# Loads of the next batch's x moved from GpSimd's queue to SyncE's, evictions and one LoRA product placed elsewhere, and the last four tiles of a block (not two) multiplied group by group

## The chip, the cores and the metric

The kernel runs on one core of one Trainium2 chip. The metric is the time of one execution on the device, in microseconds (us). The engines are TensorE (PE), VectorE (DVE), ScalarE (ACT), GpSimd (POOL) and SyncE (SP), which only issues DMAs here.

## The reference

For two batches of 1024 tokens with 2048 features, an attention-like product and a feed-forward layer follow each other, each with a residual:

```
x = x + q(layernorm(x)) @ q(ctx)          # q: fake quantisation to 0..255 with scale and zero point
h = layernorm(x)
x = x + h @ kernel + bias + lora(h)       # lora: per-gate A_eff, B_eff and a shared pair, rank 32
```

The context is 2048 x 2048 for each batch, the feed-forward weight is 2048 x 2048 and shared by both.

## The kernel before, in words

Each batch has eight tiles of 128 tokens (`TILES`), the output columns are cut into four blocks of 512 (`NBLK`), and the 16 slices of 128 of the contraction are cut into four groups of four (`NG`, `GU`). The attention phase multiplies quantised integers in bf16 (`group1`, L1026): one matmul for each tile and slice. The feed-forward phase splits the activation y and the weight w into a high and a low half in f16 and takes three matmuls for each tile and slice (`base_group`, L1218), then two for the LoRA term (`delta`, L1232). Each tile owns one PSUM bank, so a tile's block may start when DVE has evicted that bank's last result (`bank_free`, L1021).

Nothing is scheduled by a planner: every engine runs its own list, written by hand, in order, and semaphores join the lists.

- SP loads ctx and w in pieces of 1 MB into `stage`, which has two halves. ACT converts a piece into `ring[..., 0, ...]` (`conv_ctx` L785, `conv_w` L802), DVE makes the second half of it (`w_group` L1491) or clips and recentres it (`ctx_group` L1459). A half of `stage` is free for the next load only then, and a group's place in `ring` is free when PE has used that group for the last tile (`ring_free`, `base_done`).
- For the feed-forward phase DVE normalises a tile into `xn`, ACT writes its high half to `hl` (`split_hi` L775), DVE its low half (`low2` L1533), and SP issues a DMA transpose of each (`turn_high` L360, `turn_low` L365) into `lhs`.
- The LoRA input product (`lora_in` L1239) takes a transposed A (`a_st`, loaded by `load_a` L492) and the bank of another tile.
- A *lap* is one run of the loop over blocks 1 to 3 of the feed-forward phase (`pe.Fori` L1331). In the laps of the first batch the other engines also prepare the second batch: each lap loads three tiles of x into `xn` (`load_next_x` L607, on POOL), DVE, ACT and DVE quantise them (`norm_next` L1394, `quantise_next` L759), ACT stores them to DRAM and counts `q_rows`, and the next load into `xn` waits for that count. DVE also takes the peak of the next weight block from staged pieces between two tiles (`max_of_w` L1689), POOL reduces it over the partitions, and `product_scale` (L1721) makes the scale, without which ACT can't convert the next weights.
- At the change of batch SP issues the transposes of the second batch's tiles (`turn_next` L439). Tile t may overwrite its columns of `lhs` when PE has finished the first batch's last block for that tile (`base_done`). SP's list there: two loads of ctx, tiles 0 to 4, the third load of ctx, tile 5, the fourth load, tiles 6 and 7 (L499 to L509).

A *tail* is the last tiles of a block taken group by group: group 0 for every tail tile, then group 1, and so on. It frees a group's place in `ring` before the block ends. Before, a tail of two tiles stands at the end of the last attention block (L1154) and of the laps (`last_bases` L1183); the last block of the second batch has none.

Of the kernel before, what the change touches and what calls it, by code (L numbers as in the profile page):

```python
# [29 lines left out]
def build(nc, x, ctx_in, par, w, bias, lora_a, lora_b, lora_as, lora_bs, out):  # L30
    NBATCH, TOK, D = x.shape
    KT = D // P
    TILES = TOK // P
# [27 lines left out]
    with ExitStack() as es:  # L61
# [119 lines left out]
        evicted = sem("evicted")  # L181
        x_in = [sem(f"x_in{n}") for n in range(TILES)]
# [168 lines left out]
        def _(sp):  # L351
# [126 lines left out]

            def load_b(b, j, h):

                i = half_b(b, j, h)
                sp.wait_ge(converted, grp_b(b, j, h) - 1)
                g0 = b * GPB + 2 * h
                cols = bass.ds(j * NW, NW)
                for half in range(2):
                    p0 = half * R2
                    sp.dma_start(stage[p0:p0 + RANK, i % 2, 0:2, :],
                                 bg_scratch[:, g0:g0 + 2, cols]).then_inc(stage_in[i % 2], 16)
                    sp.dma_start(stage[p0 + RANK:p0 + R2, i % 2, 0:2, :],
                                 lora_bs[:, cols].unsqueeze(1).to_broadcast([RANK, 2, NW])).then_inc(stage_in[i % 2], 16)  # L490
# [8 lines left out]
            for b in range(NBATCH):  # L499
                if b:  # L500
                    load_ctx(b, 0, [0, 1])
                    for t in range(5):
                        turn_next(b, t)
# [32 lines left out]
                load_b(b, 1, 1)  # L536
                with sp.Fori(2, NBLK) as j:
                    if b == 0:
                        w_peaks_block(j)
                    w_block(b, j)  # L540
                    load_b(b, j, 0)
                    load_b(b, j, 1)

# [12 lines left out]
        def _(pool):  # L556
# [49 lines left out]

            def load_next_x(b, t):  # L607

                pool.wait_ge(q_rows, t + SUMS * b)
                pool.sem_inc(go, 1)  # L610
                pool.dma_start(xn[:, :], x_tile[b][bass.ds(t, 1), :, :].rearrange("a p d -> p (a d)")).then_inc(x_in[0], 16)
# [66 lines left out]
            for b in range(NBATCH):  # L678
# [26 lines left out]
                if b + 1 < NBATCH:  # L705

                    pool.wait_ge(y_lo, TILES * (b + 1))
                with pool.Fori(1, NBLK - 1) as j:
                    if b + 1 < NBATCH:
                        load_next_x(b + 1, LNB * (j - 1))  # L710
                    add_bias(b, j, j + blk2(b, 0), True)
                    next_bias(j, j + blk2(b, 0))
                    if b + 1 < NBATCH:
                        for i in range(1, LNB):
                            load_next_x(b + 1, LNB * (j - 1) + i)
# [5 lines left out]
                if b + 1 < NBATCH:  # L721
                    load_next_x(b + 1, LNL)
                add_bias(b, NBLK - 1, blk2(b, NBLK - 1), True)
                if b + 1 < NBATCH:
                    for t in range(LNL + 1, TILES):
                        load_next_x(b + 1, t)
# [292 lines left out]
        def _(pe):  # L1019
# [132 lines left out]
            def first_by_tile(b, j):  # L1152

                tail = 2 if j == NBLK - 1 else 0  # L1154
# [28 lines left out]
            def last_bases(k):  # L1183

                for t in (TILES - 2, TILES - 1):
                    bank_free(k, t)
                for g in range(NG):
                    for t in (TILES - 2, TILES - 1):
# [62 lines left out]
            for b in range(NBATCH):  # L1251
# [16 lines left out]
                def base0_pair():  # L1268
# [17 lines left out]
                    for t in range(2):  # L1286
                        rest_group(t, 2)
                    pe.wait_ge(converted, grp_w(b, 0, 3) + 1)
# [17 lines left out]
                lora_in(b, 0)  # L1306
# [24 lines left out]
                with pe.Fori(1, NBLK if b + 1 < NBATCH else NBLK - 1) as j:  # L1331
                    tiles_of(j, range(TILES - 2))
                    delta(TILES - 4)
                    delta(TILES - 3)
                    last_bases(j + blk(b, 1, 0))
                    delta(TILES - 2)
                    delta(TILES - 1)
# [6 lines left out]
        def _(dve):  # L1344
# [49 lines left out]
            def norm_next(b, t, lap=None):  # L1394

                dve.wait_ge(x_in[0], t * 16 + 16 * (1 + 1))
# [385 lines left out]
            for b in range(NBATCH):  # L1782
# [26 lines left out]
                evict1(b, j, 2)  # L1809
                norm2(b, 1)  # L1810
                evict1(b, j, 3)
# [3 lines left out]
                evict1(b, j, 4)  # L1815
                evict1(b, j, 5)
                evict1(b, j, 6)
                evict1(b, j, 7)
# [40 lines left out]
                with dve.Fori(1, NBLK - 1) as j:  # L1859
# [11 lines left out]
                    for t in range(5):  # L1871
# [3 lines left out]
                    for t in range(5, TILES):  # L1875
# [5 lines left out]
                if b + 1 < NBATCH:  # L1881
# [3 lines left out]
                    for t in range(6):  # L1885
# [3 lines left out]
                    for t in range(6, TILES):  # L1889
# [46 lines left out]
```

## Time and profile before

| | us |
|---|---|
| three runs | 1040.86, 1041.74, 1045.02 (median 1041.74) |
| the profiled execution, time | 1042.47 |
| its span in the profile | 1040.9 |
| PE busy | 992.6 (95%) |
| DVE, ACT, POOL busy | 539.1, 296.1, 216.1 |
| mean granted TensorE clock | 0.994 |

PE is busy nearly throughout. Its matmuls overlap and the profile models their ends: a row of one matmul shows 0.38 us, though the next starts sooner. So what is to be found is idle time of PE, and the views that show it are the waits of PE and its timeline, where a row ends with the idle time before it and who released it. A row of a DMA issue on SP or POOL (SPq, POOLq) shows how long the issue took on that engine; the time to landing is in the view of the DMA issues.

### The profile page before, as it was taken

How to read it: one execution, taken by the hardware profiler on the slowest of the kernel's cores; microseconds unless marked ns; L12 is line 12 of the kernel's file. 1: busy time of each engine (PE TensorE's matmuls, PEld its weight loads, DVE VectorE, ACT ScalarE, POOL GpSimd, SP SyncE). 2: the span in 40 equal slices, each digit the busy share in tenths (PEclk: the TensorE clock that was granted, in tenths of full speed). 3: DMA queues.
4: the chain of work that ended last, by engine and by line, in shares of the span. 5: the costliest groups of instructions: out<-in, count | busy, mean ns of one | idle time of the engine just before them, and what ended most of it. 6: DMA issues, size and time to landing. Idle time of an engine off the chain costs nothing.

```text
span 1040.9 us, 11977 instructions
## 1 busy us (share of the span) xinstructions
PE 992.6 (95%) x4640; PEld 460.9 (44%) x4663; DVE 539.1 (52%) x757; ACT 296.1 (28%) x213; POOL 216.1 (21%) x231
## 2 busy tenths in 40 slices
PE   2899999899999989999999999989999999999997
PEld 1343444355544434444444444444554444444443
DVE  7775868888554565454413865869442033015001
ACT  4663422364131142132214531255230021012000
POOL 3001100020115015013311643311105005005000
PEclk9999999999999999999999999999999999999999
DMA  8889971788764245446699852569934025004001
GB/s 364 295 247 366 392 295 29 171 163 194 192 223 162 111 167 177 173 146 207 252 261 284 322 198 84 108 145 165 224 118 162 31 101 161 20 33 149 11 31 40
DMA packets 140138, 181.48 MB, mean 174 GB/s; under 512 B 112704, under 2 KB 112960, under 8 KB 127552
## 3 DMA queue, kind: packets, MB, share of 16 engines
q1 hardware_dynamic: 125472, 118.51, 39.6%
q0 software_dynamic: 13472, 58.20, 15.7%
q10 hardware_dynamic: 1152, 4.19, 1.0%
q8 instruction: 27, 0.44, 0.2%
q14 instruction: 15, 0.12, 0.0%
HBM read 124.26 MB, written 29.36 MB: 148 GB/s over the span
## 4 chain that ended last, share of the span: by engine, by line
PE 62%; DVE 13%; DMA 8%; ACT 6%; issue 6%; POOL 3%; SPq 0%; DVEq 0%; POOLq 0%; ACTq 0%
PE psum L1029 17%; PE psum L1224 13%; PE psum L1226 13%; PE psum L1225 13%; DMA xn<-in_x 3%; DMA stage<-in_w 3%; POOL x L655 2%; DVE ring L1495 2%; PE psum L1247 2%; DVE hl L1541 2%; ACT ring L807 1%; DMA lhs<-in_lora_b 1%; PE psum L1091 1%; DVE stats L1521 1%; DVE stats L1406 1%
## 5 line engine op out<-in xcount | busy, mean ns | idle before, releaser
L1224 PE MATMUL psum<-ring,lhs 128*128 128x512 f16 x1000 | 379.6, 380 | 8.4 <-DVE ring L1495 7.3
L1226 PE MATMUL psum<-ring,lhs 128*128 128x512 f16 x1000 | 379.8, 380 | 0.0
L1225 PE MATMUL psum<-ring,lhs 128*128 128x512 f16 x1000 | 379.7, 380 | 0.0
L1029 PE MATMUL psum<-ring,lhs 128*128 128x512 bf16 x1002 | 226.8, 382 | 4.5 <-DVE ring L1461 2.0
L1029 PEld LDWEIGHTS psum<-ring,lhs 128*128 128x128 bf16 x1024 | 100.4, 98 | 126.5 <-issue 5.1
L1224 PEld LDWEIGHTS psum<-ring,lhs 128*128 128x128 f16 x1000 | 98.0, 98 | 129.1 <-DVE ring L1495 10.4
L1226 PEld LDWEIGHTS psum<-ring,lhs 128*128 128x128 f16 x1000 | 98.0, 98 | 118.4 <-issue 0.6
L1225 PEld LDWEIGHTS psum<-ring,lhs 128*128 128x128 f16 x1000 | 98.0, 98 | 116.7 <-issue 0.8
L1548 DVE SCALAR_TENSOR_TENSOR x<-psum,sc,x 128x512 f32 (+1 forms) x63 | 44.6, 746 | 194.0 <-PE psum L1236 193.2
L655 POOL TENSOR_TENSOR x<-x,bias_sb 128x512 f32<-128x512 f32 (+1 forms) x64 | 94.0, 1492 | 153.0 <-ACT x L938 123.9
L807 ACT ACTIVATE ring<-stage,sc 128x2048 f16<-128x2048 f32 x32 | 63.6, 1999 | 198.0 <-PE psum L1226 137.5
L1495 DVE SCALAR_TENSOR_TENSOR ring<-stage,sc,ring 128x2048 f16<-128x2048 f32 x32 | 75.0, 2349 | 64.2 <-ACT ring L807 60.8
L795 ACT ACTIVATE ring<-stage,pats_sb,sc 128x2048 int16<-128x2048 f32 x30 | 62.5, 2091 | 88.8 <-DMA stage<-in_ctx_in 47.3
L674 POOL DMA_DIRECT2D out<-x x48 | 26.4, 551 | 236.8 <-DVE x L1548 221.8
L1509 DVE SCALAR_TENSOR_TENSOR x<-psum,sc,x 128x512 f32<-128x512 f32 x64 | 45.3, 743 | 28.4 <-PE psum L1029 12.8
L629 POOL TENSOR_TENSOR x<-x,bias_sb 128x512 f32<-128x512 f32 x32 | 47.3, 1512 | 41.4 <-ACT bias_sb L934 41.4
L1461 DVE TENSOR_SCALAR ring<-ring 128x2048 bf16<-128x2048 int16 x30 | 23.6, 787 | 41.7 <-ACT ring L795 41.5
L1379 DVE BATCH_NORM_STATS2 stats<-xn 128x6 f32<-128x512 f32 x32 | 19.8, 680 | 48.7 <-DMA xn<-in_x 48.6
L783 ACT ACTIVATE hl<-xn 128x2048 f16<-128x2048 f32 x16 | 30.5, 1909 | 44.5 <-DVE xn L1531 42.1
L1541 DVE TENSOR_TENSOR hl<-xn,hl 128x2048 f16<-128x2048 f32 x16 | 36.9, 2304 | 9.1 <-ACT hl L783 8.6
L1501 DVE SCALAR_TENSOR_TENSOR b_st<-stage,sc,b_st 64x1024 f16<-64x1024 f32 x16 | 23.6, 1484 | 33.8 <-ACT b_st L814 33.7
L732 POOL DMA_DIRECT2D out<-x x14 | 7.7, 547 | 121.5 <-DVE x L1548 121.1
(174 smaller groups left out, 684.9 us busy)
## 6 DMA issues: line engine op xcount, KB each, us to landing
stage<-in_w SPq DMA_DIRECT2D x38, 1024.0 KB, 7.1
stage<-in_ctx_in SPq DMA_DIRECT2D x30, 1024.0 KB, 7.5
out<-x POOLq DMA_DIRECT2D x62, 256.0 KB, 3.5
x<-in_x POOLq DMA_DIRECT2D x8, 1024.0 KB, 11.8
xn<-in_x POOLq DMA_DIRECT2D x8, 1024.0 KB, 8.0
x<-in_x POOLq DMA_DIRECT2D x4, 2048.0 KB, 14.9
lhs<-in_lora_a POOLq DMA_DIRECT2D x4, 1024.0 KB, 10.0
lhs<-in_lora_b SPq DMA_DIRECT2D x4, 1024.0 KB, 10.2
```

Source lines behind the costliest of these rows:

```text
L629: pool.tensor_tensor(v, v, bias_sb[:, :], ALU.add).then_inc(with_col, 1)
L655: pool.tensor_tensor(v, v, bias_sb[:, :], ALU.add).then_inc(biased, 1)
L795: act.activation(ring_i[:, g, j % 2, :, :], stage[:, i % 2, :, :], ACT.Relu, bias=Z2, scale=IS2).then_inc(act_conv, 1)
L807: act.activation(ring[:, g, 0, :, :], stage[:, i % 2, :, :], ACT.Copy, scale=of_block(CW0, j)).then_inc(act_conv, 1)
L1029: last = pe.matmul(psum[:, t, :], lhs_q[:, k, t * P:(t + 1) * P], ring_q[:, g, j % 2, u, :], start=(k == 0), stop=(k == KT - 1 and not by_pe))
L1224: pe.matmul(psum[:, t, :], hi, ring[:, g, 0, u, :], start=(kk == 0), stop=False)
L1225: pe.matmul(psum[:, t, :], hi, ring[:, g, 1, u, :], start=False, stop=False)
L1226: last = pe.matmul(psum[:, t, :], lo, ring[:, g, 0, u, :], start=False, stop=False)
L1495: dve.scalar_tensor_tensor(out=ring[:, g, 1, :, :], in0=stage[:, half_w(b, g), :, :], scalar=of_block(CW0, j), in1=ring[:, g, 0, :, :], op ...
L1509: dve.scalar_tensor_tensor(out=v, in0=psum[:, t, :], scalar=S12, in1=v, op0=ALU.mult, op1=ALU.add).then_inc(evicted, 1)
L1541: dve.tensor_tensor(hl[:, 1, :], xn[:, :], hl[:, 0, :], ALU.subtract).then_inc(y_lo, 1)
L1548: dve.scalar_tensor_tensor(out=v, in0=psum[:, t, :], scalar=of_block(INVS0, j), in1=v, op0=ALU.mult, op1=ALU.add).then_inc(evicted, 1)
```

## The change

1. `load_next_x` moves from POOL's list to SP's. In a lap SP now issues the first tile ahead of the two pieces for the peaks, and the second and third between the weight pieces 1 and 2. Tile 6 comes behind the laps, tile 7 behind the first two ctx loads of the second batch. A semaphore of its own (`x_next`) counts them.
2. The tail is four tiles long, in the last attention block and in the laps.
3. `lora_in(b, 0)` stands between the third and the fourth weight group of the first two tiles, and no longer behind them.
4. DVE evicts tiles 2 to 7 of the last attention block behind the second weight group, in one run; in the laps it evicts four tiles ahead of the weight (or ctx) groups and four behind, and not five and three (or six and two).

```diff
@@ SP
+            def load_next_x(b, t):
+
+                sp.wait_ge(q_rows, t + SUMS * b)
+                if not isinstance(t, int):
+                    sp.sem_inc(go_sp, 1)
+                sp.dma_start(xn[:, :], x_tile[b][bass.ds(t, 1), :, :].rearrange("a p d -> p (a d)")).then_inc(x_next, 16)
...
                 if b:
                     load_ctx(b, 0, [0, 1])
+                    for t in range(LNL + 1, TILES):
+                        load_next_x(b, t)
                     for t in range(5):
                         turn_next(b, t)
...
+                if b + 1 < NBATCH:
+                    sp.wait_ge(y_lo, TILES * (b + 1))
                 with sp.Fori(2, NBLK) as j:
                     if b == 0:
+                        load_next_x(b + 1, LNB * (j - 2))
                         w_peaks_block(j)
-                    w_block(b, j)
+                        w_block(b, j, [0, 1])
+                        for i in range(1, LNB):
+                            load_next_x(b + 1, LNB * (j - 2) + i)
+                        w_block(b, j, [2, 3])
+                    else:
+                        w_block(b, j)
                     load_b(b, j, 0)
                     load_b(b, j, 1)
+                if b + 1 < NBATCH:
+                    load_next_x(b + 1, LNL)
@@ POOL
                 with pool.Fori(1, NBLK - 1) as j:
-                    if b + 1 < NBATCH:
-                        load_next_x(b + 1, LNB * (j - 1))
                     add_bias(b, j, j + blk2(b, 0), True)
                     next_bias(j, j + blk2(b, 0))
-                    if b + 1 < NBATCH:
-                        for i in range(1, LNB):
-                            load_next_x(b + 1, LNB * (j - 1) + i)
...
@@ PE
-                tail = 2 if j == NBLK - 1 else 0
+                tail = 4 if j == NBLK - 1 else 0
...
             def last_bases(k):
-                for t in (TILES - 2, TILES - 1):
+                for t in range(TILES - 4, TILES):
                     bank_free(k, t)
                 for g in range(NG):
-                    for t in (TILES - 2, TILES - 1):
+                    for t in range(TILES - 4, TILES):
                         base_group(t, g)
...
                     for t in range(2):
                         rest_group(t, 2)
+                    lora_in(b, 0)
                     pe.wait_ge(converted, grp_w(b, 0, 3) + 1)
...
                 base0_pair()
-                lora_in(b, 0)
...
-                    tiles_of(j, range(TILES - 2))
-                    delta(TILES - 4)
-                    delta(TILES - 3)
+                    tiles_of(j, range(TILES - 4))
+                    delta(TILES - 6)
+                    delta(TILES - 5)
                     last_bases(j + blk(b, 1, 0))
-                    delta(TILES - 2)
-                    delta(TILES - 1)
+                    for t in range(TILES - 4, TILES):
+                        delta(t)
@@ DVE
                 low2(b, 0)
-                evict1(b, j, 2)
                 norm2(b, 1)
-                evict1(b, j, 3)
                 w_group(b, 0, 0)
                 low2(b, 1)
                 w_group(b, 0, 1)
-                evict1(b, j, 4)
...
+                for t in range(2, TILES):
+                    evict1(b, j, t)
...
-                    for t in range(5):
+                    for t in range(4):
                         evict2(b, j, t)
                     for g in range(NG - 1):
                         w_group(b, j + 1, g)
-                    for t in range(5, TILES):
+                    for t in range(4, TILES):
                         evict2(b, j, t)
```

How the lists of three engines change, in the places that the prediction speaks of (the line numbers of the changed kernel differ by one to twenty).

SP in a lap of the first batch, before: the first two weight pieces, the next two, and the loads of the LoRA B pieces (`bg_scratch`).

```order
L465 REGISTER_ALU [waits converted]
L465 DMA stage<-in_w 128x2048
L461 REGISTER_ALU
L465 ISA [waits converted]
L465 DMA stage<-in_w 128x2048
L461 REGISTER_ALU
L465 DMA stage<-in_w 128x2048 [waits converted]
L461 REGISTER_ALU
L465 DMA stage<-in_w 128x2048 [waits converted]
```

The same place in the changed list:

```order
L466 DMA stage<-in_w 128x2048
L482 REGISTER_ALU
L485 ISA [waits q_rows]
L485 DMA xn<-in_x 128x2048
L482 REGISTER_ALU
L485 ISA [waits q_rows]
L485 DMA xn<-in_x 128x2048
L462 REGISTER_ALU
L466 DMA stage<-in_w 128x2048 [waits converted]
L462 REGISTER_ALU
L466 DMA stage<-in_w 128x2048 [waits converted]
```

Two loads of x, each behind a wait for `q_rows`, now stand ahead of the last two weight pieces.

DVE at the end of the second batch's attention, before: from the low half of tile 0 (L1541) to that of tile 1; L1509 is an eviction, L1531 the normalisation of tile 1, L1495 the second half of a weight group.

```order
L1541 TENSOR_TENSOR hl<-xn,hl 128x2048
L1509 SCALAR_TENSOR_TENSOR x<-psum,sc,x 128x512
L1389 RECIPROCAL sc<-sc 128x1
L1390 TENSOR_SCALAR sc<-sc 128x1
L1391 TENSOR_SCALAR sc<-sc 128x1
L1392 TENSOR_SCALAR sc<-sc 128x1
L1531 TENSOR_SCALAR xn<-x,sc 128x2048
L1509 SCALAR_TENSOR_TENSOR x<-psum,sc,x 128x512
L1495 SCALAR_TENSOR_TENSOR ring<-stage,sc,ring 128x2048
L1541 TENSOR_TENSOR hl<-xn,hl 128x2048
L1495 SCALAR_TENSOR_TENSOR ring<-stage,sc,ring 128x2048
L1509 SCALAR_TENSOR_TENSOR x<-psum,sc,x 128x512 x4
```

The changed list from the same instruction on:

```order
L1542 TENSOR_TENSOR hl<-xn,hl 128x2048
L1390 RECIPROCAL sc<-sc 128x1
L1391 TENSOR_SCALAR sc<-sc 128x1
L1392 TENSOR_SCALAR sc<-sc 128x1
L1393 TENSOR_SCALAR sc<-sc 128x1
L1532 TENSOR_SCALAR xn<-x,sc 128x2048
L1496 SCALAR_TENSOR_TENSOR ring<-stage,sc,ring 128x2048
L1542 TENSOR_TENSOR hl<-xn,hl 128x2048
L1496 SCALAR_TENSOR_TENSOR ring<-stage,sc,ring 128x2048
L1510 SCALAR_TENSOR_TENSOR x<-psum,sc,x 128x512 x6
```

Two evictions have left the way to the first weight group; all six stand behind the second.

PE in the first block of the feed-forward phase, before: the third weight group of two tiles (its high part L1204, its rest L1210), then the fourth group (L1224).

```order
L1204 MATMUL psum<-ring,lhs 128x512 [waits act_conv]
L1204 MATMUL psum<-ring,lhs 128x512 x15
L1210 MATMUL psum<-ring,lhs 128x512 [waits converted]
L1210 MATMUL psum<-ring,lhs 128x512 x7
L1224 MATMUL psum<-ring,lhs 128x512 [waits converted]
```

The changed list there; L1248 is the LoRA product.

```order
L1205 MATMUL psum<-ring,lhs 128x512 [waits act_conv]
L1205 MATMUL psum<-ring,lhs 128x512 x15
L1211 MATMUL psum<-ring,lhs 128x512 [waits converted]
L1211 MATMUL psum<-ring,lhs 128x512 x7
L1248 MATMUL psum<-lhs,ap_st 128x256 [waits evicted,a_in]
L1248 MATMUL psum<-lhs,ap_st 128x256 x31
L1225 MATMUL psum<-ring,lhs 128x512 [waits converted]
```

The 32 matmuls of the product stood behind the fourth group's 24 before; now they are ahead of the wait for it.

## Rows read from the trace of the kernel before

**Rows 1.** Waits of PE: who was waited for; us in total, times, longest.

```profile
PE psum L1224 <- DVE ring L1495: 7.3, 5, 2.6
PE psum L1204 <- ACT ring L807: 2.4, 2, 1.3
```

**Rows 2.** PE's timeline, second batch's change from attention to feed-forward: start, duration, [idle before].

```profile
681.85 3.63 PE L1204 MATMUL psum<-ring,lhs 128*128 128x512 f16 x16 [1.29 <-ACT ring L807]
...
688.70 0.39 PE L1224 MATMUL psum<-ring,lhs 128*128 128x512 f16 x1 [1.50 <-DVE ring L1495]
...
708.41 0.38 PE L1224 MATMUL psum<-ring,lhs 128*128 128x512 f16 x1 [0.50 <-issue]
```

**Rows 3.** DVE's timeline, the same change in the first and the second batch.

```profile
182.50 0.74 DVE L1509 SCALAR_TENSOR_TENSOR x<-psum,sc,x 128x512 f32<-128x512 f32 x1
183.17 2.34 DVE L1495 SCALAR_TENSOR_TENSOR ring<-stage,sc,ring 128x2048 f16<-128x2048 f32 x1
...
664.66 2.35 DVE L1495 SCALAR_TENSOR_TENSOR ring<-stage,sc,ring 128x2048 f16<-128x2048 f32 x1 [2.97 <-PE psum L1029]
666.93 2.28 DVE L1541 TENSOR_TENSOR hl<-xn,hl 128x2048 f16<-128x2048 f32 x1
```

**Rows 4.** SP's timeline there, second batch: transposes of tile 1, load of a_st.

```profile
663.88 1.79 SPq L363 DMA_TRANSPOSE lhs<-hl  x1
...
672.80 9.28 SPq L497 DMA_TRANSPOSE ap_st<-a_scratch  x1
```

**Rows 5.** DMA issues, 672.7 to 673: count, median us from issue to landing.

```profile
ap_st<-a_scratch SPq DMA_TRANSPOSE x1, 11.3
```

**Rows 6.** PE's timeline at the start of the first batch's blocks 2 and 3.

```profile
387.35 0.39 PE L1224 MATMUL psum<-ring,lhs 128*128 128x512 f16 x1 [2.61 <-DVE ring L1495]
...
479.63 0.39 PE L1224 MATMUL psum<-ring,lhs 128*128 128x512 f16 x1 [1.48 <-DVE ring L1495]
```

**Rows 7.** Windows of PE: stretch, length, busy (count), granted clock, DMA share, GB/s.

```profile
387.50:391.00 3.50, 3.50 (x10) 0.52 0.54 166
```

**Rows 8.** DVE's timeline: the first statistics of a next tile of x.

```profile
316.55 2.47 DVE L1379 BATCH_NORM_STATS2 stats<-xn 128x6 f32<-128x512 f32 x4 [8.77 <-DMA xn<-in_x]
```

**Rows 9.** POOL's timeline in the first lap.

```profile
304.95 0.54 POOL L611 DMA_DIRECT2D xn<-in_x  x1 [0.39 <-issue]
316.01 11.82 POOL L655 TENSOR_TENSOR x<-x,bias_sb 128x512 f32 x8 [10.53 <-issue]
```

**Rows 10.** SP's timeline: the last issue ahead of the laps.

```profile
302.10 0.43 SPq L489 DMA_DIRECT2D stage<-in_lora_bs  x1
```

**Rows 11.** Landing of loads of x: the page's median, and that of 304.95.

```profile
xn<-in_x POOLq DMA_DIRECT2D x8, 1024.0 KB, 8.0
...
xn<-in_x POOLq DMA_DIRECT2D x1, 1024.0 KB, 11.6
```

**Rows 12.** SP's timeline at the change of batch.

```profile
506.39 12.16 SPq L446 DMA_TRANSPOSE lhs<-q_scratch  x1
...
535.24 2.44 SPq L446 DMA_TRANSPOSE lhs<-q_scratch  x1
...
544.96 0.33 SPq L386 DMA_DIRECT2D stage<-in_ctx_in  x1
545.39 4.62 SPq L446 DMA_TRANSPOSE lhs<-q_scratch  x1
550.15 0.48 SPq L386 DMA_DIRECT2D stage<-in_ctx_in  x1
```

**Rows 13.** Landing of ctx loads: that of 550.15, and the page's median.

```profile
stage<-in_ctx_in SPq DMA_DIRECT2D x1, 1024.0 KB, 5.1
...
stage<-in_ctx_in SPq DMA_DIRECT2D x30, 1024.0 KB, 7.5
```

**Rows 14.** ACT's and DVE's timelines: conversion of the fourth ctx group.

```profile
557.60 2.09 ACT L795 ACTIVATE ring<-stage,pats_sb,sc 128x2048 int16<-128x2048 f32 x1 [3.09 <-PE psum L1226]
...
559.73 0.69 DVE L1461 TENSOR_SCALAR ring<-ring 128x2048 bf16<-128x2048 int16 x1 [3.23 <-ACT ring L795]
```

More of the change, by code:

```diff
@@ L181, in build @@
         evicted = sem("evicted")
+        x_next = sem("x_next")
         x_in = [sem(f"x_in{n}") for n in range(TILES)]
@@ L605, in store_a_part @@
                                a_part[c].rearrange("p (q i) -> p q i", q=NQ // 2)).then_inc(ag_dram[c], 16)
[L607 to L611, printed above, removed]
             def largest(n, src, dst):
@@ L704, in _ @@
                 store(b, 0, blk(b, 1, 0))
-                if b + 1 < NBATCH:
-                    pool.wait_ge(y_lo, TILES * (b + 1))
                 with pool.Fori(1, NBLK - 1) as j:
-                    if b + 1 < NBATCH:
-                        load_next_x(b + 1, LNB * (j - 1))
                     add_bias(b, j, j + blk2(b, 0), True)
                     next_bias(j, j + blk2(b, 0))
-                    if b + 1 < NBATCH:
-                        for i in range(1, LNB):
-                            load_next_x(b + 1, LNB * (j - 1) + i)
                     if b == 0:
@@ L720, in _ @@
                     store(b, j, j + blk(b, 1, 0))
-                if b + 1 < NBATCH:
-                    load_next_x(b + 1, LNL)
                 add_bias(b, NBLK - 1, blk2(b, NBLK - 1), True)
-                if b + 1 < NBATCH:
-                    for t in range(LNL + 1, TILES):
-                        load_next_x(b + 1, t)
                 if b + 1 < NBATCH:
@@ L1394, in norm_next @@
             def norm_next(b, t, lap=None):
-                dve.wait_ge(x_in[0], t * 16 + 16 * (1 + 1))
+                dve.wait_ge(x_next, t * 16 + 16)
                 statistics([xn[:, c * NW:(c + 1) * NW] for c in range(NBLK)], lap)
@@ L1814, in _ @@
                 w_group(b, 0, 1)
-                evict1(b, j, 4)
-                evict1(b, j, 5)
-                evict1(b, j, 6)
-                evict1(b, j, 7)
+                for t in range(2, TILES):
+                    evict1(b, j, t)
                 stats2(b, 2)
@@ L1884, in _ @@
                         norm_next(b + 1, t)
-                    for t in range(6):
+                    for t in range(4):
                         evict2(b, NBLK - 1, t)
@@ L1888, in _ @@
                         ctx_group(b + 1, 0, g)
-                    for t in range(6, TILES):
+                    for t in range(4, TILES):
                         evict2(b, NBLK - 1, t)
```

## The prediction, made blind

> **What bounds the kernel now.** I read PE's waits first, then its timeline around each of them, then the lists of the engines named there. PE works 95% of the span, and behind the first 100 us it waits in few places. Five times it waits for the second half of a weight group (7.3 us), twice for ACT's half of one (2.4 us) [rows 1]; twice each means once in each batch. The pace is 0.217 us a matmul: 16 take 3.63 us of which the last row is 0.38 [rows 2]. Idle time is counted from a modelled end 0.38 behind a start, so a wait really costs 0.16 more than its row shows. Three kinds of place matter.
>
> *From attention to feed-forward.* In the second batch PE waits 1.29 for ACT's third group, 1.50 for the fourth, 0.50 for the transposes of tile 3 [rows 2]. That last one is the point: behind it PE can be no earlier than the chain of DVE, ACT and SP which makes tile 3.
>
> *The laps of the first batch.* At 387.35 PE waits 2.61 (2.77 really) for block 2's third group, at 479.63 1.48 (1.64) for block 3's fourth [rows 6]. Behind the first wait the granted clock of the next 3.5 us is 0.52, about the lower of its two levels, 1.2 and not 2.4 GHz [rows 7]: 3.5 x 0.48 = 1.68 us more. For waits of 1.66 us or less I take no such price, and block 3's is put in at 1.64 alone.
>
> *The change of batch*, where PE does not wait now: the last ctx group is ready at 559.73 + 0.69, just in time [rows 14].
>
> **The change part by part.**
>
> *Attention's end: tail, evictions, LoRA product.* Two evictions leave the way to the first weight group; one holds DVE for 183.17 - 182.50 = 0.67 [rows 3], so 1.3 us. In the second batch that group also waited 2.97 for PE to free its place (at 664.66) [rows 3]; with a tail of 64 matmuls and not 32 the place is free after 16 of the 64, which is 48 x 0.217 = 10.4 us ahead of the end of attention and not 24 x 0.217 = 5.2. So the wait goes. What is late next is the high half of tile 1: SP gets it at 663.88 [rows 4], and DVE starts the low half at 666.93 [rows 3]. The chain behind can move up by at most 3.0 us. I take 3.0 there. In the first batch no such wait is shown: 1.3 us from the two evictions, at most 3.0 as in the other batch.
>
> The LoRA product is 32 matmuls of half the columns, some 3.5 us of PE time that only move. In its new place it covers the wait for the fourth group (1.66). It needs its A: issued at 672.80, landed 11.3 later at 684.1 [rows 4, 5]; as PE comes to the product at about 687 now and load and PE move up together, 3 us are to spare. The sum stays bounded by tile 3's chain, so these places give **-1.3 and -3.0, together -4.3**. Bounds: nothing (last rival but one) to -6.0.
>
> The six evictions behind the second group take 6 x 0.67 = 4.0 us, and bank 7, which the product needs, is free long before 684.
>
> *x loads on SP.* In a lap the weights wait for the scale, the scale for the third tile's normalisation, and the three tiles go through `xn` one by one. POOL issues the first load at 304.95, beside the peak pieces; it lands 11.6 later [rows 9, 11] and DVE starts at 316.55 [rows 8]. SP is free at 302.53 [rows 10] and now issues x ahead of those pieces. Nearest price: the median 8.0 [rows 11]. Landing is 310.5, 6.0 earlier; with 11.6 it is 314.1, 2.4 earlier. Second and third load wait for the tile before them as now. So the chain to block 2's third group moves up 6.0 (at least 2.4) where 2.77 is needed. The wait of 2.77, the slow clock of 1.68 and the 1.64 of block 3 go: **-6.1** (with 2.4, -5.7). The weight pieces 2 and 3 now queue behind SP's wait for the second tile, which costs nothing: they need their half of `stage`, free only behind the scale. POOL, which stood idle for 10.53 behind its load [rows 9], gets free for the bias sums; only evictions wait for those, later.
>
> The Trainium skill (DMA: Bandwidth & Descriptors, Issuing engines are not separate DMA queues) says that DMAs from all issuing engines share the same 16 DMA engines and that another issuer saves only time on the sequencer. The rows agree in so far as POOL's loads land in 8.0 and SP's ctx loads in 7.5 [rows 11, 13]; by that rule alone the move would be worth 0 and the sum 6.1 higher (second rival).
>
> *Tail and evictions in the laps.* The earlier freeing of `ring` is covered by the chain above, so it brings nothing by itself. The fourth group of a block now waits behind four evictions: 4 x 0.67 + 2.35 = 5.0 us from the block's start, and PE needs it after 36 matmuls, 7.8 us. Cover 2.8 us; what is later than that counts fully.
>
> *The change of batch: the tail of the last lap.* Here it costs. SP may overwrite tile 4's columns only when PE has done that tile. In a tail of two tiles 4 and 5 are done early; in a tail of four each is done in the last group: behind tile 4 come 3 x 12 matmuls and 8 of the LoRA term, 44 x 0.217 = 9.5 us. With E for the end of the block: tile 4's transpose is issued at E - 9.5, takes 2.44 as at 535.24 [rows 12], and only behind it stands the third ctx load, at E - 7.0. It lands 5.1 later [rows 13]; ACT 2.09 and DVE 0.69 [rows 14] make it ready at E + 0.9, and PE wants it at E + 8 x 0.217 = 1.7: no wait. The fourth load stood 550.15 - 544.96 = 5.19 behind the third, with a transpose of 4.62 between them [rows 12], the same order as now: E - 1.8. It lands at E + 3.3 and is ready at E + 6.1. PE wants it at E + 12 x 0.217 = 2.6. **PE waits 3.5 us, and as that is more than 2.77, the slow clock comes with it: +1.7; together +5.2.** Below: the second transpose takes 2.44 too, a wait of 1.3 without the slow clock. Above: the first takes 4.62 and both loads land in 7.5 [rows 13], 2.2 + 2.4 more for the third group (a wait of 3.8), and 4.6 more for the fourth (8.1 in all), with the clock 9.8. I take the middle value since its order of issues is that of rows 12.
>
> The Trainium skill (TensorE: Matmul & The Clock Gate, Part 1: The HAM clock gate) holds that half rate is the default and activity has to release it. The 0.52 agrees; without it the new wait would cost 3.5 and the sum be 1.7 lower.
>
> *Sum:* -4.3 - 6.1 + 5.2 = -5.2 us. The profiled execution took 1042.47 (span 1040.9), so 1037.3 for one like it; it lies 0.7 over the median 1041.74 of the three runs, so as a median **1036.5**.
>
> **Rivals.**
>
> 1. *The change of batch stays cheap* (transpose issued in 2.44): -4.3 - 6.1 + 1.3 = -9.1, 1032.6. For it: the one at 535.24 took that. Against it: the one behind a ctx load took 4.62 [rows 12]. Chance 0.17.
> 2. *The laps gain nothing*: the x chain is bound by transfers that share the DMA engines, whoever issues them: -4.3 + 5.2 = +0.9, 1042.6. For it: the load took 11.6 beside two weight pieces. Against it: x now goes first. Chance 0.11.
> 3. *The attention ends gain nothing*, as ACT or a transpose holds tile 3 where it is: -6.1 + 5.2 = -0.9, 1040.8. For it: DVE's chain there has several partners; against it: the 2.97 of waiting for PE. Chance 0.14.
> 4. *Slower*: at the change of batch both transposes take what the one at 506.39 took, 12.16 [rows 12], since the DMA engines are still full of the residual's loads, which POOL, freed of x, issues earlier. The third group is then ready at E - 9.5 + 12.3 + 5.1 + 2.8 = E + 10.7, a wait of 9.0; the fourth load goes at E + 15.5, is ready at E + 23.4 and wanted at E + 11.6, 11.8 more; with the clock twice 24.2. -10.4 + 24.2 = +13.8, 1055.5. It decides from the point where the place costs over 15.6. Against it: those loads are earlier, thus over by then. Chance 0.06.
>
> **How the numbers follow.** The forecast has 0.52. A measurement of this kernel can tell about 0.5% from no change: 5.2 us, so faster is below 1036.5 and slower above 1046.9. The forecast lies on the lower bound, so its chance goes half to each side: faster 0.26 + 0.17 = 0.43, same 0.26 + 0.11 + 0.14 = 0.51, slower 0.06. The range is 1031.5 to 1043.0: it takes in rivals 1 to 3 and most of the bounds, and leaves out rival 4 and the largest price of the batch change.
>
> **What would show it.** Right: no wait of PE at the third group of block 2 nor the fourth of block 3, and no clock under 0.9 there; the waits of 1.3 and 1.5 at both attention ends gone, with a wait for tile 3's transposes of 1 to 2 us left; at the change of batch a new wait of about 3.5 us for the fourth ctx group, the load issued behind tile 5's transpose, then a granted clock near one half. Wrong: no such wait there, or weight groups of the laps as late as now.

## Result and the profile after

| | before | after |
|---|---|---|
| median (lowest to highest), us | 1043.01 (1040.86 to 1045.02), 8 runs | 1038.91 (1037.19 to 1040.49), 8 runs |
| ratio, 95% interval | | 0.9962 [0.9949, 0.9975] |
| the profiled execution, time (span) | 1042.47 (1040.9) | 1037.85 (1036.3) |

The changed kernel is 0.4% faster, within the half per cent that the prediction called no change; the forecast was 1036.5. To see where the time went, cut PE's timeline at the first matmul of each part. Every kernel of this study is in the table, so that an edit can be seen to act in its own part alone. Lengths are in us, and the last column is the median of the runs. Starts are rounded to a tenth before they are subtracted, so a length can be 0.1 off. The changed kernel, e1, e2 and e3 have the same lists in the first part and show 105.8 to 106.9 there: in that column a difference under about 1 us says nothing by itself.

| kernel | batch 0: end of attention to block 1 | batch 0: blocks 1 to 3 | batch 1: attention | batch 1: end of attention to block 1 | median |
|---|---|---|---|---|---|
| before | 105.5 | 265.8 | 111.2 | 104.5 | 1043.01 |
| after | 106.0 | 260.0 | 116.8 | 100.3 | 1038.91 |
| e1_ctx_first | 105.8 | 259.7 | 111.1 | 100.3 | 1032.28 |
| e2_lap_tail2 | 106.9 | 260.1 | 111.2 | 100.3 | 1033.10 |
| e3_x_on_pool | 106.3 | 267.4 | 117.0 | 100.3 | 1045.35 |
| e4_att_end_back | 105.4 | 259.9 | 117.2 | 104.4 | 1042.06 |
| e5_bias_late | 104.1 | 259.4 | 111.3 | 100.3 | 1030.39 |
| e6_split3_first | 103.8 | 259.7 | 111.4 | 100.3 | 1030.50 |
| e7_att_tail2 | 105.6 | 259.6 | 111.4 | 106.4 | 1038.03 |
| e8_evict_order | 105.2 | 259.7 | 111.4 | 100.3 | 1032.39 |
| e9_lora_back | 106.8 | 260.4 | 111.4 | 100.3 | 1033.05 |
| e10_ctx_bias_split | 100.9 | 259.6 | 111.4 | 100.3 | 1027.81 |
| e11_before_tail4 | 105.8 | 265.7 | 111.4 | 100.3 | 1038.73 |
| e12_before_bias_late | 104.3 | 268.4 | 111.1 | 101.8 | 1039.11 |

From before to after: the part ahead of the first column is 0.6 shorter (187.1 to 186.5), then +0.5, -5.8, +5.6 and -4.2, and from block 1 of the second batch to PE's last matmul it is 258.8 in both. That is -4.5 of the 4.6 by which the profiled executions differ. So the change gains 10 us in two places and gives 5.6 of them back at the change of batch.

PE's waits in the changed kernel (who was waited for; us in total, times, longest), those ahead of the first 100 us left out:

```profile
PE psum L1030 <- DVE ring L1462: 5.9, 3, 4.0
...
PE psum L1225 <- issue: 2.1, 1, 2.1
...
PE psum L1205 <- ACT ring L808: 1.2, 1, 1.2
PE psum L1217 <- DMA lhs<-hl: 1.1, 1, 1.1
...
PE psum L1248 <- DVE x L1549: 0.6, 1, 0.6
PE psum L1225 <- DVE ring L1496: 0.6, 1, 0.6
```

The 7.3 us in five waits for second halves of weights [rows 1] are down to one wait of 0.6, at the start of block 1 (last line). What is new is the 4.0 in the first line: the attention product L1030 waits for a group of ctx (the other two of its waits lie in the first 100 us). PE's timeline there, and windows of PE around it (stretch, length, then PE, PEld, DVE, ACT, POOL busy, granted clock, DMA share, GB/s):

```profile
552.48 2.54 PE L1030 MATMUL psum<-ring,lhs 128*128 128x512 bf16 x11
558.99 4.29 PE L1030 MATMUL psum<-ring,lhs 128*128 128x512 bf16 x12 [3.97 <-DVE ring L1462]
```

```profile
555.50:559.00 3.50, 0.01 (x1) 0.02 (x2) 0.73 (x2) 2.09 (x1) 0.00 (x0) 0.96 0.97 202
559.00:562.50 3.50, 3.50 (x10) 1.30 (x11) 3.43 (x5) 0.00 (x0) 0.17 (x1) 0.55 1.04 275
562.50:566.00 3.50, 3.50 (x18) 1.61 (x17) 1.71 (x4) 0.93 (x1) 2.00 (x4) 1.00 0.99 360
```

PE stops behind three of tile 0's four groups and waits 3.97, really 4.13. Over the next 3.5 us the granted clock is 0.55, near the lower of its two levels (3.5 x 0.45 = 1.6 us more), and 1.00 in the 3.5 us after that. SP's timeline shows why the group is late, and ACT's and DVE's what it still had to pass:

```profile
545.10 0.53 SPq L387 DMA_DIRECT2D stage<-in_ctx_in  x1
545.72 4.71 SPq L447 DMA_TRANSPOSE lhs<-q_scratch  x1
550.53 0.53 SPq L387 DMA_DIRECT2D stage<-in_ctx_in  x1
```

```profile
556.11 2.09 ACT L796 ACTIVATE ring<-stage,pats_sb,sc 128x2048 int16<-128x2048 f32 x1 [3.29 <-DMA stage<-in_ctx_in]
```

```profile
558.24 0.69 DVE L1462 TENSOR_SCALAR ring<-ring 128x2048 bf16<-128x2048 int16 x1 [3.43 <-ACT ring L796]
```

The fourth load is issued at 550.53, behind a transpose of 4.71, and lands 556.11 - 550.53 = 5.6 later; ACT and DVE add 2.82.

In the first batch's attention end the SP rows did move, but the landings did not. Landings there (issues of one short stretch: count, KB, us from issue to landing), before, of the low half of tile 1 (issued at 187.73) and the third weight piece (191.30):

```profile
lhs<-hl SPq DMA_TRANSPOSE x1, 7.0
...
stage<-in_w SPq DMA_DIRECT2D x1, 1024.0 KB, 6.0
```

After, the same two, issued at 186.01 and 187.95, and the bias of 256 KB issued by POOL at 186.93:

```profile
lhs<-hl SPq DMA_TRANSPOSE x1, 8.5
...
stage<-in_w SPq DMA_DIRECT2D x1, 1024.0 KB, 9.2
...
bias_sb<-in_bias POOLq DMA_DIRECT2D x1, 256.0 KB, 8.1
```

187.73 + 7.0 = 194.7 became 186.01 + 8.5 = 194.5, and 191.30 + 6.0 = 197.3 became 187.95 + 9.2 = 197.2. Issues 1.7 and 3.4 us earlier landed 0.2 and 0.1 earlier. Tile 3, which PE takes behind the LoRA product, starts where it did. Its first matmul, before and after:

```profile
226.14 0.38 PE L1224 MATMUL psum<-ring,lhs 128*128 128x512 f16 x1 [0.52 <-issue]
```

```profile
225.95 0.38 PE L1225 MATMUL psum<-ring,lhs 128*128 128x512 f16 x1 [2.15 <-issue]
```

The product took in the 1.50 that PE waited for the fourth weight group in this batch too, and the wait ahead of tile 3 grew by 1.63 instead.

### The profile page after: what moved, and what is told of

Same layout as the page of the kernel before. It is cut to its first block, busy times and chain, and to the rows that moved or that the text cites. A ratio compares the mean times of both kernels' runs of the same rounds, so it can differ in the third digit from the quotient of the medians.

```text
span 1036.3 us, 11977 instructions
## 1 busy us (share of the span) xinstructions
PE 990.3 (96%) x4640; PEld 460.8 (44%) x4663; DVE 537.8 (52%) x757; ACT 296.1 (29%) x213; POOL 209.0 (20%) x223
## 4 chain that ended last, share of the span: by engine, by line
PE 79%; DVE 10%; ACT 5%; DMA 4%; issue 2%; SPq 1%; POOL 0%; DVEq 0%; ACTq 0%; POOLq 0%
PE psum L1225 18%; PE psum L1227 18%; PE psum L1226 18%; PE psum L1030 17%; PE psum L1248 2%; DMA stage<-in_ctx_in 2%; DMA stage<-in_w 1%; DVE ring L1496 1%; DVE hl L1542 1%; PE psum L1092 1%; PE psum L1237 1%; PE psum L1236 1%; DVE stats L1522 1%; DVE stats L1407 1%; ACT ring L796 1%
## 5 line engine op out<-in xcount | busy, mean ns | idle before, releaser
L1030 PE MATMUL psum<-ring,lhs 128*128 128x512 bf16 x1002 | 228.4, 384 | 8.5 <-DVE ring L1462 5.9
L1030 PEld LDWEIGHTS psum<-ring,lhs 128*128 128x128 bf16 x1024 | 100.8, 99 | 132.1 <-DVE ring L1462 7.6
L1226 PEld LDWEIGHTS psum<-ring,lhs 128*128 128x128 f16 x1000 | 97.9, 98 | 117.0
L669 POOL TENSOR_TENSOR x<-x,bias_sb 128x512 f32<-128x512 f32 (+1 forms) x64 | 91.5, 1453 | 144.9 <-ACT x L939 118.5
L796 ACT ACTIVATE ring<-stage,pats_sb,sc 128x2048 int16<-128x2048 f32 x30 | 62.7, 2092 | 104.5 <-DMA stage<-in_ctx_in 75.7
```

The costliest lines, as they stand in the source:

```text
L669: pool.tensor_tensor(v, v, bias_sb[:, :], ALU.add).then_inc(biased, 1)
L796: act.activation(ring_i[:, g, j % 2, :, :], stage[:, i % 2, :, :], ACT.Relu, bias=Z2, scale=IS2).then_inc(act_conv, 1)
L1030: last = pe.matmul(psum[:, t, :], lhs_q[:, k, t * P:(t + 1) * P], ring_q[:, g, j % 2, u, :], start=(k == 0), stop=(k == KT - 1 and not by_pe))
L1226: pe.matmul(psum[:, t, :], hi, ring[:, g, 1, u, :], start=False, stop=False)
```

## Experiments

Each ratio is against runs of the kernel before on the same chip; the lengths of parts are in the table above.

**The change of batch: ctx loads first.** In SP's list:

```diff
-                    for t in range(5):
+                    for t in range(4):
                         turn_next(b, t)
-                    load_ctx(b, 0, [2])
-                    turn_next(b, 5)
-                    load_ctx(b, 0, [3])
-                    turn_next(b, 6)
-                    turn_next(b, 7)
+                    load_ctx(b, 0, [2, 3])
+                    for t in range(4, TILES):
+                        turn_next(b, t)
```

> Changed kernel, but SP issues the third and fourth load of the second batch's ctx before the transpose of tile 4 instead of behind tiles 4 and 5. Theory: TensorE's wait of 4 us at the change of batch, and the 3.5 us at a granted clock of 0.55 behind it, are there because these two loads stand behind transposes that wait for the first batch's tiles 4 and 5. Then both go, the stretch from the start of the second batch's attention to its end falls from 116.8 to about 111.2 us, and the time from 1038.9 to about 1033.3 us. Rival: the fourth group's place in the ring comes free only with the last tile of the block, so its conversion is late whatever SP does; then a wait of 1 us or more stays there with the slow clock behind it, and the time falls by under 2 us.

1032.28 us, 0.9898 [0.9879, 0.9918]; the second batch's attention takes 111.1. SP's timeline and the window from the start of that attention:

```profile
532.46 1.24 SPq L387 DMA_DIRECT2D stage<-in_ctx_in  x2
543.40 1.93 SPq L447 DMA_TRANSPOSE lhs<-q_scratch  x1
```

```profile
552.90:556.40 3.50, 3.50 (x17) 1.61 (x17) 2.98 (x5) 0.39 (x1) 0.00 (x0) 1.00 1.05 228
```

The loads go 12.6 and about 17 us sooner, the transpose of tile 4 still waits for PE until 543.40, and PE works through at full clock. The theory holds, and the rival falls: the place in the ring is free in time.

**The tail in the laps.** `last_bases` and the laps' loop back to two tiles, VectorE's evictions in the laps back to five and three, six and two; of the edit, the first lines:

```diff
-                for t in range(TILES - 4, TILES):
+                for t in range(TILES - 2, TILES):
                     bank_free(k, t)
```

> Changed kernel, but the tails in the laps of the feed-forward are two tiles again (with VectorE's evictions placed as before), and the loads of x stay on SP. Theory: what the laps gained (5.8 us) is due to the loads of x alone and stays, and what the change of batch lost (5.6 us) is due to the tail of four and goes: about 1033.3 us. Rival: the laps gained by the tail of four, since it frees the places in the ring earlier; then the waits in the laps come back (4 us of waits and the slow clock behind them), the change of batch gains as much, and the time stays at 1038 to 1040 us.

1033.10, 0.9908 [0.9888, 0.9927]. The laps stay at 260.1 and the attention is back at 111.2. So the tail of four in the laps, with the place of VectorE's evictions that was undone beside it, brings nothing there, and it is what makes tiles 4 and 5 late for SP.

**The loads of x back on GpSimd.** In POOL's list, with the same lines out of SP's:

```diff
+                    if b + 1 < NBATCH:
+                        load_next_x(b + 1, LNB * (j - 1))
                     add_bias(b, j, j + blk2(b, 0), True)
                     next_bias(j, j + blk2(b, 0))
+                    if b + 1 < NBATCH:
+                        for i in range(1, LNB):
+                            load_next_x(b + 1, LNB * (j - 1) + i)
```

> Changed kernel, but the loads of the next batch's x are on GpSimd's queue again; tails, evictions and the LoRA product stay as changed. Theory: the waits of TensorE in blocks 2 and 3 of the first batch's feed-forward come back with their slow clock, block 1 to the end of the laps takes 5 to 6 us more, and the change of batch stays as it is: about 1044.5 us. Rival: the tail of four covers late weights by itself, so the laps stay without waits: about 1039 us.

1045.35, 1.0025 [1.0014, 1.0037]. The laps take 267.4, 7.4 more than after. PE's timeline at block 2's start, and the window behind:

```profile
388.37 0.39 PE L1225 MATMUL psum<-ring,lhs 128*128 128x512 f16 x1 [3.01 <-DVE ring L1496]
...
393.27 0.39 PE L1225 MATMUL psum<-ring,lhs 128*128 128x512 f16 x1 [2.13 <-DVE ring L1496]
```

```profile
393.30:396.80 3.50, 3.50 (x10) 1.34 (x11) 1.28 (x1) 1.14 (x1) 0.41 (x1) 0.57 0.92 286
```

The waits return, and the slow clock behind the second of them. The tail of four doesn't cover them: the loss is 1.6 over the 265.8 of before. DVE's first statistics of a next tile show the chain's start, in the changed kernel and in this one (316.55 before [rows 8]):

```profile
311.93 1.29 DVE L1380 BATCH_NORM_STATS2 stats<-xn 128x6 f32<-128x512 f32 x2 [3.08 <-DMA xn<-in_x]
```

```profile
317.64 2.47 DVE L1380 BATCH_NORM_STATS2 stats<-xn 128x6 f32<-128x512 f32 x4 [8.84 <-DMA xn<-in_x]
```

The lead of 4.6 us over the kernel before stays the same to the statistics of the third tile (359.98 before, 355.35 after) and to ACT's first conversion for block 2 (372.62 and 367.98), and POOL's reduction of the peaks starts ahead of that conversion by 9.5 and 10.0 us (363.11 and 357.95). So in this lap it is the place of the first load that counts; neither the place of the other two nor POOL's free time adds to it.

**The end of the attention phase as before.** Tail, evictions and LoRA product in their old places; of the edit, the tail:

```diff
-                tail = 4 if j == NBLK - 1 else 0
+                tail = 2 if j == NBLK - 1 else 0
```

> Changed kernel, but the end of the attention phase is as before in all three points (tail of two tiles, VectorE's evictions 2 and 3 between the steps of tiles 0 and 1, the first LoRA product behind the first pair of tiles). Theory: the second batch's attention end loses its 4.2 us and the first batch's loses nothing, since there the earlier issue was given back by transposes and weights that landed later: about 1043 us. Rival one: the first batch's end loses the 1.3 us that were forecast for it too: 1044.5 us. Rival two: the second batch gained by the loads' new place and not by these three edits: 1039 us.

1042.06, 0.9995 [0.9984, 1.0006]. The second batch loses 4.1, the first nothing (105.4). So the loss of 1.3 that the forecast stands for is not there.

**The three edits of that place apart.** Each is the kernel of e1_ctx_first with one of the three undone, and the last is the kernel before with the tail alone. The tail is two again:

```diff
-                tail = 4 if j == NBLK - 1 else 0
+                tail = 2 if j == NBLK - 1 else 0
```

> The kernel of e1_ctx_first, but the last attention block has a tail of two tiles again, while VectorE's evictions and the LoRA product stay as changed. Theory: the tail of four frees the first groups' places in the ring sooner (by 5 us for the first), so that the conversions of the weights, VectorE's second halves and the low half of tile 1 come early; without it the second batch loses most of its 4.1 us: 1035.5 to 1036.5 us. Rival: the evictions' place did it, and the tail alone is worth under 1 us: 1032 to 1033.3 us.

1038.03, 0.9961 [0.9947, 0.9975]: the second batch loses 6.1, more than the 3.2 to 4.2 of the expectation. DVE's timeline, in this kernel and in the changed one, at the first weight group:

```profile
658.47 2.35 DVE L1494 SCALAR_TENSOR_TENSOR ring<-stage,sc,ring 128x2048 f16<-128x2048 f32 x1 [4.24 <-PE psum L1028]
```

```profile
660.06 2.34 DVE L1496 SCALAR_TENSOR_TENSOR ring<-stage,sc,ring 128x2048 f16<-128x2048 f32 x1
```

With a tail of two DVE waits 4.24 for PE to free the place; with four there is no wait, and the group starts 669.3 - 660.06 = 9.2 us ahead of the feed-forward phase and not 663.4 - 658.47 = 4.9. This kernel is worse than the one before (106.4 against 104.5), and by the trace that is the clock. With the product in its new place the waits of 1.50 and 0.50 [rows 2] become one of 2.17 ahead of tile 3, at 702.34, and tile 3 starts as late as before (39.0 and 38.8 us behind the first feed-forward matmul). Behind that wait the granted clock is 0.55, which costs the 1.6 us (3.5 x 0.45) that the expectation lacked:

```profile
702.30:705.80 3.50, 3.46 (x9) 1.28 (x10) 3.39 (x5) 2.10 (x2) 0.83 (x1) 0.55 1.00 149
```

VectorE's evictions 2 and 3 back between the steps of tiles 0 and 1:

```diff
                 low2(b, 0)
+                evict1(b, j, 2)
                 norm2(b, 1)
+                evict1(b, j, 3)
                 w_group(b, 0, 0)
...
```

> The kernel of e1_ctx_first, but VectorE's evictions of tiles 2 and 3 stand between the steps of tiles 0 and 1 again, while the tail of four and the LoRA product stay. Theory: with a tail of four these two tiles are done long before, so the evictions cost VectorE only their 0.7 us each and the second batch loses 0 to 1.4 us: 1032.3 to 1033.7 us. Rival: the evictions' place was the gain, and the second batch loses 3 to 4 us: 1035.5 to 1036.5 us.

1032.39, 0.9912 [0.9897, 0.9927]: nothing, in either batch. In the first one the low half is issued at 187.79 and the piece at 191.18, as in the kernel before, and they land 6.9 and 5.8 later:

```profile
lhs<-hl SPq DMA_TRANSPOSE x1, 6.9
...
stage<-in_w SPq DMA_DIRECT2D x1, 1024.0 KB, 5.8
```

187.79 + 6.9 = 194.7 and 191.18 + 5.8 = 197.0 once more. So the evictions' place moves the issues, and the landings stay.

The LoRA product back behind the first pair of tiles:

```diff
                         rest_group(t, 2)
-                    lora_in(b, 0)
...
                 base0_pair()
+                lora_in(b, 0)
```

> The kernel of e1_ctx_first, but the first LoRA product stands behind the first pair of tiles again. Theory: its new place covers a wait for the fourth group of weights (1.5 to 2 us) in the first batch alone, since in the second VectorE has made that group 2 us before TensorE wants it; and in the first batch tile 3 is waited for afterwards in any case, which takes the same time in again: 1032.3 to 1032.9 us. Rival: the place is worth its cover in each batch: 1034 to 1036 us.

1033.05, 0.9908 [0.9888, 0.9928]: the second batch has no wait without the product's cover, as expected; the first is 1.0 longer in the profile, and the median lies between the two expectations. The trace sides with the theory. The 1.0 lies ahead of the product, where PE waits 1.85 for the low half of tile 1 (0.76 in e1_ctx_first); behind that, 1.50 for the fourth group and 0.41 for tile 3 stand against 2.19 for tile 3 there. So by these two traces the product's place is worth nothing in the first batch.

The tail of four alone, on the kernel before:

```diff
-                tail = 2 if j == NBLK - 1 else 0
+                tail = 4 if j == NBLK - 1 else 0
```

> The kernel before, with one edit alone: the last attention block's tail is four tiles. Theory: the tail is the whole gain of the second batch's attention end, with no eviction and no product moved: 4 us less there, 0 to 0.5 us less in the first batch, 1038 to 1039 us beside 1042.5 us. Rival: VectorE's evictions have to move with it: under 2 us less, 1040.5 us or more.

1038.73, 0.9959 [0.9943, 0.9975]. The tail alone gives the second batch its 100.3, the whole gain, and the first batch nothing (105.8).

**What holds the first batch's attention end.** Both edits go on e1_ctx_first. The bias later:

```diff
+                pool.wait_ge(act_conv, act_w(b, 0, 2) + 1)
                 pool.wait_ge(psum_full, (blk(b, 0, NBLK - 1) + 1) * TILES)
```

> The kernel of e1_ctx_first, and in both batches GpSimd's load of the first bias waits until ScalarE has converted the third piece of weights. Theory: the first batch's attention end kept its waits since the low half of tile 1 and the third piece of weights share the DMA engines with this load of 256 KB. Then the low half lands about 1 us sooner, the piece 1 to 1.5 us sooner, TensorE's waits there (0.76 and 1.29 us in e1_ctx_first) shrink by 1 to 2 us, and the time goes to 1030.5 to 1031.5 us. Rival: the two transposes and the 2 MB of weights limit themselves; then both land as before and the time stays at 1032.3 us.

1030.39, 0.9892 [0.9875, 0.9909]. Landings of the two transfers in e1_ctx_first (issued at 186.92 and 188.84):

```profile
lhs<-hl SPq DMA_TRANSPOSE x1, 8.3
...
stage<-in_w SPq DMA_DIRECT2D x1, 1024.0 KB, 9.1
```

and without the bias beside them (186.47 and 188.44):

```profile
lhs<-hl SPq DMA_TRANSPOSE x1, 4.9
...
stage<-in_w SPq DMA_DIRECT2D x1, 1024.0 KB, 6.5
```

They land 3.8 and 3.0 us sooner, where about 1 and 1 to 1.5 were expected. PE's wait for tile 3 stays (1.96), and here the slow clock follows it, with 0.64 in the first 3.5 us and 0.88 in the next (3.5 x 0.36 + 3.5 x 0.12 = 1.7 us more):

```profile
223.60:227.10 3.50, 3.44 (x11) 1.35 (x12) 3.37 (x6) 2.10 (x2) 0.73 (x1) 0.64 0.96 179
```

The intervals of this run and of the next overlap that of e1_ctx_first; what shows their gain is the landings and the waits.

The split of tile 3 ahead of two row terms:

```diff
                 row_term(0)
+                split_hi(b, 3)
                 row_term(1)
+                root(b, 1, 4)
                 row_term(2)
-                norm2_rows(3)
+                row_term(3)
```

> The kernel of e1_ctx_first, and ScalarE splits off the high half of tile 3 before it adds the row terms of tiles 1 and 2, not behind them. Theory: TensorE's wait ahead of tile 3 (2.19 us in the first batch) is there because ScalarE's list holds three row terms of 1.9 us ahead of that split, not because of the loads; the split then starts 3 us sooner, the wait goes, and the time falls by about 2 us, to 1030 us. Rival: the weights or VectorE's list bound tile 3, or tile 4 is late instead: 1032.3 us.

1030.50, 0.9890 [0.9873, 0.9907]. ACT's timeline in the changed kernel, three row terms and the split:

```profile
211.42 5.77 ACT L939 ACTIVATE x<-x,sc 128x2048 f32<-128x2048 f32 x3
217.10 1.89 ACT L784 ACTIVATE hl<-xn 128x2048 f16<-128x2048 f32 x1
```

and in this one, with the split behind one of them:

```profile
211.94 1.99 ACT L937 ACTIVATE x<-x,sc 128x2048 f32<-128x2048 f32 x1
214.40 1.91 ACT L782 ACTIVATE hl<-xn 128x2048 f16<-128x2048 f32 x1 [0.47 <-DVE xn L1532]
```

PE's wait of 2.15 ahead of tile 3 is gone. Both together:

> The kernel of e1_ctx_first with both the late load of the bias (e5_bias_late) and the early split of tile 3 (e6_split3_first). Theory: the two remove different waits of the first batch's attention end (tile 1 and the third piece of weights; tile 3), so their gains of 1.9 and 1.8 us mostly add: 1028.5 to 1029 us. Rival: both only bring tile 3's low half sooner and overlap: 1030.3 us.

1027.81, 0.9857 [0.9837, 0.9878], the fastest kernel here. The first batch's end takes 100.9, nearly the second's 100.3. That is 4.9 less than in e1_ctx_first, where the two apart gave 1.7 and 2.0: without the wait for tile 3 the slow clock that e5_bias_late had behind it is gone too. So the expectation of 1028.5 to 1029 was too high. Of PE's waits in this part one line is left:

```profile
PE psum L1249 <- DVE x L1550: 0.4, 1, 0.4
```

**Whether the bias explains the missed 1.3.** The kernel before, with the late bias alone (the line of e5_bias_late's diff):

> The kernel before, with one edit alone: the late load of the bias of e5_bias_late. Question: does the load of the bias cost the first batch's attention end anything without the change's earlier issues? Theory: it meets the low half of tile 1 there too (that took 7.0 us to land), but the weights go out 3.4 us later than in the changed kernel and are free of it; so under 0.7 us is gained, and it is the change that put the weights beside the bias: 1042 us or more beside 1042.5 us. Rival: the load of the bias cost the same 1.9 us before: 1040.5 us; then it doesn't tell why the earlier issue brought nothing.

1039.11, 0.9965 [0.9951, 0.9979]. The theory falls: the bias cost the kernel before as well, 1.2 in the first batch and 2.7 in the second, by the parts. In the first, the low half's issue takes 1.76 on SP and not 3.52, so the weight piece goes out at 189.47 and not at 191.30. (Its laps are 2.6 longer in the table: in the profiled execution, the longest of the five with 1040.92, PE waits 6.8 there for second halves of weights, where the kernel before waits 4.3. Why is not known.) With it out of the way in both, the first batch's end is 104.3 without the change's edits and 104.1 with them, so they would bring 0.2 there, less than the spread of that column. Tile 3 does start 1.0 sooner with them (36.7 us behind the start of the part, and 37.7 without), but the wait ahead of it is 1.96 and not 0.39, and the slow clock follows only there (0.64 against 1.00).

## Why the prediction was right or wrong

**Laps, -6.1: measured -5.8.** The waits and the slow clock of blocks 2 and 3 are gone as forecast, and e3_x_on_pool brings them back by putting the loads back. The chain started 316.55 - 311.93 = 4.6 us sooner, not 6.0: the load went out at 303.21 and landed in 8.7, where 302.53 and 8.0 were taken. That is still over the 2.77 needed. The tail of four brought nothing in the laps, as said (e2_lap_tail2).

The rule that the DMA engines are shared whoever issues (the Trainium skill, DMA: Bandwidth & Descriptors, Issuing engines are not separate DMA queues) would have made this move worth 0. It was worth 5.8; what counted was the place of the first load in the order of issues, ahead of the pieces for the peaks. Of the 4.6 us, 1.7 are the earlier issue (304.95 to 303.21) and 2.9 the landing (11.6 to 8.7).

**Change of batch, +5.2: measured +5.6.** The wait was forecast at 3.5, with 1.7 of slow clock, and came at 4.13 with 1.6. The load was issued 552.48 - 550.53 = 1.95 ahead of the second batch's start (1.8 forecast) and landed in 5.6 (5.1 taken). The mechanism, a tail that makes SP's transposes late and with them the loads queued behind, is shown from both sides, by e1_ctx_first (the order) and e2_lap_tail2 (the tail). The Trainium skill (TensorE: Matmul & The Clock Gate, Part 1: The HAM clock gate) has the full clock depend on activity: the trace agrees, with 0.55 in the 3.5 us behind the wait, 1.00 in the next 3.5, and 1.00 at the same place in e1_ctx_first, which has no wait.

**Second batch's attention end, -3.0: measured -4.2.** The right mechanism, under-sized. The place in the ring came free as worked out, and e11_before_tail4 shows that the tail is all of it. I had bounded the chain by 3.0, the time from SP's high half to DVE's low half. But SP's low half went out at 665.45, 3.8 us sooner (3.5 counted from the end of attention), and also ahead of the bias (issued at 670.19); it landed in 4.4 and not in 7.6. So the wait for tile 3, which I left standing, went too.

**First batch's attention end, -1.3: measured +0.5 behind a start 0.6 earlier, so nothing that stands out of the spread.** This is the step that failed: "1.3 us from the two evictions". e8_evict_order shows that their place is worth nothing: it moves SP's issues and not the landings. The end was held by two other things, the load of the bias beside the transposes and weights, and ACT's three row terms ahead of tile 3's split; e5_bias_late, e6_split3_first and e10_ctx_bias_split take 1.7, 2.0 and 4.9 out of it. I had named tile 3's chain as the bound and yet let the sum gain what was ahead of it, and tile 3 started at 225.95 where it had started at 226.14. The forecast that the waits for weights go at both ends was thus wrong for the first: 1.2 for ACT's third group is left there, 1.1 for the low half of tile 1, and 2.15 for tile 3.

The misses are +1.2 and -1.2 at the two attention ends, +0.3 and +0.4 elsewhere: 0.7 in the sum, only since the first two cancel, which is luck. The forecast time itself is 2.4 low (1036.5 and 1038.91). 1.3 of that is the kernel before, at 1043.01 in its eight runs and not at the 1041.74 of three; the rest is the gain, 4.1 between the medians where 5.2 was forecast.

Left open: why some waits of about 2 us are followed by the slow clock and others are not, and what the two edits of e10_ctx_bias_split bring on the kernel before, which was not tried.

## What to carry to other kernels

When work is grouped so that several tiles end together, look at who waits for the first of them to end, and at what is queued behind that waiter: here two loads that needed nothing of PE stood behind transposes that did, and moving them ahead was worth 5.7 us in that part (116.8 to 111.1), and 6.6 between the medians. An earlier issue is a gain only if the landing moves; add issue and time to landing before counting it. A chain that bounds a stage takes the whole gain of anything ahead of it, so find the instruction on it that could go later.

## What was not expected of the hardware

A load of 256 KB, issued by GpSimd, cost transfers of SP far more than its own size suggests. Beside it a transpose landed in 8.3 and a weight piece in 9.1; without it in 4.9 and 6.5. The bias loaded later landed in 3.6. In the changed kernel's second batch, where the transpose went out ahead of the bias, it took 4.4. That these transfers share engines fits this; how the engines divide their time among them was not measured.

The prediction put a price on the clock behind a wait of 2.77 and none behind one of 1.66. Between them the length alone does not decide. Ahead of tile 3 a wait of 2.15 in the changed kernel left the clock at 1.00 in the 3.5 us behind it; one of 2.17 in e7_att_tail2 was followed by 0.55, and one of 1.96 in e5_bias_late by 0.64.
